# Attention layers of a transformer on one core: two heads to a column of the q and k stacks, a second product for the causal mask of the maxima, and GpSimd for the second standardisation

## The chip, the core and the metric

The kernel runs on one core of one Trainium2 chip. The core has five engines that work beside each other: TensorE (PE, with its weight loads shown apart as PEld), VectorE (DVE), ScalarE (ACT), GpSimd (POOL) and SyncE (SP), which here only issues transfers. The metric is the device time of one execution in microseconds, less is better.

## The reference, cut to what matters

The program is an adaptive layer norm around a four-layer transformer (16 sequences of 512 tokens, 128 features, 16 heads of 8 features, causal mask and ALiBi slopes), followed by a mixture of experts. The change touches only the attention of the transformer and the layer norm behind it.

```
def mha(x, mask, Wi, bi, Wo, bo):            # x: (16, 512, 128), H = 16 heads, HD = 8
    qkv = x @ Wi.T + bi
    q, k, v = jnp.split(qkv, 3, axis=-1)     # each reshaped to (B, H, T, HD)
    scores = jnp.einsum('bhqd,bhkd->bhqk', q, k) / math.sqrt(HD)
    scores = scores + mask[None]             # causal: -inf above the diagonal; ALiBi: slope * distance
    attn = jax.nn.softmax(scores, axis=-1)
    out = jnp.einsum('bhqk,bhkd->bhqd', attn, v)
    return out.transpose(0, 2, 1, 3).reshape(B, T, D) @ Wo.T + bo

for i in range(L):                           # L = 4
    xn = layer_norm(x, ln1_w[i], ln1_b[i])
    x = x + mha(xn, mask, ...)
    xn = layer_norm(x, ln2_w[i], ln2_b[i])   # "the second layer norm" below
    h = jax.nn.gelu(xn @ ffn1_w[i].T + ffn1_b[i], approximate=False)
    x = x + (h @ ffn2_w[i].T + ffn2_b[i])
```

## The kernel before

The program has three parts that follow one another: modulation_program (to about 79 us), transformer_program (to about 3510 us) and experts_program. The transformer is a run of 64 steps, one for each layer and sequence. They are software-pipelined by hand: `body(k, u)` is written once for every engine, is called for one iteration after the other, and in each iteration works on five neighbouring steps at once. Offset 3 is the load of the rows, offset 2 the first layer norm, q, k and the filling of the stacks, offset 1 the row maxima of the scores, offset 0 the exponentials and the weighted values, offset -1 the projection, the second layer norm and the feed-forward.

**The order.** An iteration has 16 slots. A slot of PE is: the transposed scores for the exponentials of a group of four heads (`scores_for_exp`, twice, called T below; slots 0, 4, 8 and 12 are the widest, 2 heads x 512 columns each, then 384, 256 and 128), the weighted values of the slot two before (`weighted_values`, pv), and between them the tiles of the table WORK: 44 score tiles for the maxima (S below, `SCORE_COUNTS` a slot) and 19 other tiles by the table MISC (q in slot 6, k in 8, v in 9, ln2T in 11, ffn1 in 12, ffn2 in 13 to 15, and so on). All tiles of WORK rotate over three PSUM banks `W`; PE waits for the reader of the bank's tile before (`bank_free`, L343 and others), and each engine works strictly in its written order.

**The stacks.** q and k are split into three bf16 parts and written through DRAM into q_stack and k_stack, 128 partitions x 16 heads x 512 columns, one column of rows per head: 48 rows of parts, 2 rows of maxima (in q), 3 of ALiBi, and then constant rows: from row 96 fifteen rows that make the mask of T (KSTEP = 111), from row 111 sixteen rows that make the causal mask of S. So a T product takes 111 rows where it crosses the diagonal and 96 elsewhere, an S product 128 and 96 (`KROW`), and each diagonal block is a product of its own:

```
for rows, k0, k1 in ((KROW, 0, i * P), (P, i * P, width)):     # S, one head
    if k1 > k0:
        last = nc.tensor.matmul(out[:, m * width + k0:m * width + k1], QS[p][0:rows, h, i * P:(i + 1) * P],
                                KS[p][0:rows, h, k0:k1], start=True, stop=True)
```

DVE reduces each S tile to negated maxima (`nmax`, L529); after eight heads they are split in two bf16 parts, transposed on PE (mT0, mT1), copied by DVE to nmT and written by two transfers into the two rows of q_stack that T reads (`maxima`, L240). Since S uses the same rows, `refill` writes zeros there (L232).

**The second layer norm.** In slot 7 PE projects, DVE adds the residual and takes mean and variance (var2). POOL raises the variance to the power -1/2 in slot 8 (rs2, L657), DVE standardises at the head of its slot 10 (`standardise`, L519, four instructions), PE transposes in slot 11 (ln2T, L376), ACT scales it into xnT2 and the feed-forward starts in slot 12. POOL also masks the diagonal of the exponentials in each slot (L628 and L630; pv of two slots later waits for it), makes the rest parts of q and k in slots 7 to 10 (`rest` L615, `low` L620), standardises the first layer norm in slots 0 to 3 (L643) and adds biases (xb, x1b).

## Time and profile before

| | |
|---|---|
| median of 3 runs | 4059.33 us (4057.58 to 4060.58) |
| the profiled execution, its own time | 4056.38 us |
| its span | 4054.7 us |
| PE busy | 3541.7 us, 87% |
| PE weight loads | 2175.6 us, 54% |
| DVE busy | 2918.2 us, 72% |
| ACT busy | 2258.5 us, 56% |
| POOL busy | 1657.6 us, 41% |
| mean granted TensorE clock | 0.954 of 2.4 GHz |
| DMA, mean share of its 16 engines | about 34% |

The shares are means over three very different parts. The transformer takes most of the span, and in its steady state the iterations repeat; so a change inside an iteration counts some 62 times, and the place to read is one iteration: where PE waits in it, for whom, and at what clock PE then runs. A busy PE is not a PE at its peak.

### The profile page before, as it was taken

How to read it: one execution, taken by the hardware profiler on the slowest of the kernel's cores; microseconds unless marked ns; L12 is line 12 of the kernel's file. 1: busy time of each engine (PE TensorE's matmuls, PEld its weight loads, DVE VectorE, ACT ScalarE, POOL GpSimd, SP SyncE). 2: the span in 40 equal slices, each digit the busy share in tenths (PEclk: the TensorE clock that was granted, in tenths of full speed). 3: DMA queues.
4: the chain of work that ended last, by engine and by line, in shares of the span. 5: the costliest groups of instructions: out<-in, count | busy, mean ns of one | idle time of the engine just before them, and what ended most of it. 6: DMA issues, size and time to landing. Idle time of an engine off the chain costs nothing. (4 is left out here: it accounts for less than half of the span.)

```text
span 4054.7 us, 85065 instructions
## 1 busy us (share of the span) xinstructions
PE 3541.7 (87%) x30724; PEld 2175.6 (54%) x30724; DVE 2918.2 (72%) x7352; ACT 2258.5 (56%) x3443; POOL 1657.6 (41%) x2965
## 2 busy tenths in 40 slices
PE   0589989898998989899999899998989899599999
PEld 0255555555555555555555555555555555377776
DVE  5477777777777777777777777777777776277776
ACT  0256666666666666666666666666666666333333
POOL 3344444444444444444444444444444443111110
PEclk9999999999999999999999999999999999799999
DMA  5333333333333333333333333333333332111110
GB/s 157 81 82 84 84 84 84 84 84 84 76 80 81 81 79 84 84 84 84 83 82 80 79 82 84 84 84 84 84 84 84 76 79 60 51 32 32 31 31 19
DMA packets 181344, 309.27 MB, mean 76 GB/s; under 512 B 32904, under 2 KB 130576, under 8 KB 168096
## 3 DMA queue, kind: packets, MB, share of 16 engines
q1 hardware_dynamic: 180960, 304.23, 33.6%
q8 instruction: 232, 3.80, 0.4%
q14 instruction: 152, 1.25, 0.1%
HBM read 224.39 MB, written 75.55 MB: 74 GB/s over the span
## 5 line engine op out<-in xcount | busy, mean ns | idle before, releaser
L529 DVE TENSOR_REDUCE nmax<-work 128x1 f32<-128x384 f32 (+3 forms) x2816 | 1705.1, 637 | 699.0 <-PE work L343 682.5
L418 ACT ACTIVATE probsT<-scoresT 128x1024 f32<-128x1024 f32 (+3 forms) x2048 | 1377.8, 705 | 993.7 <-PE scoresT L308 989.5
L343 PE MATMUL work<-k_stack,q_stack 128*128 128x128 bf16 (+3 forms) x7168 | 1038.6, 249 | 316.3 <-DVE nmax L529 257.4
L343 PEld LDWEIGHTS work<-k_stack,q_stack 128*128 128x128 bf16 (+1 forms) x7168 | 498.6, 98 | 1008.5 <-DVE nmax L529 514.8
L308 PE MATMUL scoresT<-q_stack,k_stack 111*128 111x128 bf16 (+3 forms) x7168 | 939.3, 250 | 11.6 <-DMA q_stack<-nmT 8.9
L628 POOL TENSOR_TENSOR words<-words 1x1 f32<-1x1 f32 x1024 | 188.6, 184 | 1753.4 <-ACT probsT L418 1745.3
L324 PE MATMUL pv<-probsT,v_padded 128*32 128x512 f32 (+3 forms) x8192 | 809.9, 469 | 0.3 <-POOL probsT L630 0.2
L308 PEld LDWEIGHTS scoresT<-q_stack,k_stack 111*128 111x128 bf16 (+1 forms) x7168 | 582.4, 101 | 205.8 <-issue 94.8
L630 POOL TENSOR_SCALAR_AFFINE_SELECT probsT<-probsT 128x512 f32<-128x512 f32 x1024 | 641.7, 627 | 0.0
L519 DVE TENSOR_SCALAR xh<-x,mv,rs 128x128 f32<-128x128 f32 x256 | 311.3, 1275 | 4.0 <-POOL rs L657 4.0
L385 PE MATMUL work<-w_of,hT 128*128 128x128 f32 x2048 | 284.6, 282 | 20.3 <-ACT hT L457 20.0
L957 PEld LDWEIGHTS expert_ps<-w_e,hidden 128*128 128x128 f32 x2048 | 242.7, 192 | 71.0 <-ACT hidden L1037 32.0
L324 PEld LDWEIGHTS pv<-probsT,v_padded 128*32 128x32 f32 x8192 | 164.7, 110 | 208.8 <-issue 148.8
L385 PEld LDWEIGHTS work<-w_of,hT 128*128 128x128 f32 x2048 | 248.5, 192 | 36.6 <-issue 30.2
L380 PE MATMUL work<-xnT,w_of 128*128 128x512 f32 x512 | 264.6, 620 | 2.3 <-ACT xnT L450 1.0
L957 PE MATMUL expert_ps<-w_e,hidden 128*128 128x128 f32 x2048 | 250.6, 277 | 4.9 <-ACT hidden L1037 3.5
L949 PE MATMUL hidden_ps<-h2T,w_e 128*128 128x512 f32 x512 | 243.9, 604 | 0.0
L1037 ACT ACTIVATE hidden<-hidden_ps,b_e 128x512 f32<-128x512 f32 x256 | 159.5, 682 | 150.7 <-PE hidden_ps L949 150.7
L457 ACT ACTIVATE hT<-work,w_of 128x512 f32<-128x512 f32 x256 | 170.4, 686 | 65.5 <-PE work L380 64.4
L643 POOL TENSOR_SCALAR xh<-x_ln,mv,rs 128x128 f32<-128x128 f32 x256 | 201.8, 788 | 0.1
L1161 DVE SCALAR_TENSOR_TENSOR acc<-expert_ps,gates,acc 128x128 f32<-128x128 f32 x448 | 125.9, 343 | 91.1 <-PE expert_ps L957 86.9
L1195 POOL TENSOR_TENSOR rs_e<-mv_e,nhalf_e 128x4 f32<-128x4 f32 x16 | 18.0, 1123 | 395.3 <-DVE mv_e L1057 395.3
(125 smaller groups left out, 3329.2 us busy)
## 6 DMA issues: line engine op xcount, KB each, us to landing
parts_dram<-parts SPq DMA_DIRECT2D x128, 384.0 KB, 2.8
w_of<-wof_dram SPq DMA_DIRECT2D x64, 707.0 KB, 9.0
q_stack<-parts_dram SPq DMA_DIRECT2D x128, 192.0 KB
k_stack<-parts_dram SPq DMA_DIRECT2D x128, 192.0 KB
x_ln<-residual_stream SPq DMA_DIRECT2D x64, 256.0 KB, 7.4
q_stack<-parts_dram SPq DMA_DIRECT2D x128, 128.0 KB
k_stack<-parts_dram SPq DMA_DIRECT2D x128, 128.0 KB
x_res<-residual_stream SPq DMA_DIRECT2D x64, 256.0 KB, 7.3
```

The costliest lines, as they stand in the source:

```text
L308: last = nc.tensor.matmul(ST[v][:, a, q0 - j * P:q1 - j * P], KS[p][0:rows, h, j * P:(j + 1) * P], QS[p][0:rows, h, q0:q1], start=True, st ...
L324: last = nc.tensor.matmul(PV[32 * a:32 * a + 32, j * P:T], Vp[p][:, j, 4 * r + a, :], PT[:, j, a, 0:T - j * P], start=(s in (0, 12)), stop ...
L343: last = nc.tensor.matmul(out[:, m * width + k0:m * width + k1], QS[p][0:rows, h, i * P:(i + 1) * P], KS[p][0:rows, h, k0:k1], start=True, ...
L380: last = nc.tensor.matmul(out[:, :], wof[p][:, (2 + c) * D:(3 + c) * D], xnT2[:, :], start=True, stop=True)
L385: last = nc.tensor.matmul(out[:, 0:P], hT[:, c, b * P:(b + 1) * P], wof[p][:, (6 + c) * D:(7 + c) * D], start=(c == 0), stop=(c == 3))
L418: nc.scalar.activation(PT[:, j, 2 * v:2 * v + 2, 0:width], ST[v][:, :, 0:width], ACT.Exp).then_inc(exp_done, 1)
L519: last = nc.vector.tensor_scalar(dst[:, b, :], src[:, b, :], mv[:, b, 0:1], rs[:, b:b + 1], ALU.subtract, ALU.mult)
L529: nc.vector.tensor_reduce(nmax[:, h:h + len(heads), i], src[:, 0:len(heads) * (i + 1) * P].rearrange("p (h c) -> p h c", h=len(heads)), AX ...
L630: nc.gpsimd.affine_select(out=blk, in_=blk, pattern=[[0, 4], [1, P]], compare_op=ALU.is_ge, fill=0.0, base=0, channel_multiplier=-1).then_ ...
L643: last = nc.gpsimd.tensor_scalar(xh1[:, s, :], x_ln[u % 2][:, s, :], mv1[:, s, 0:1], rs1[:, s:s + 1], ALU.subtract, ALU.mult)
L949: last = nc.tensor.matmul(hp[e % 2][:, c, :], w1[:, e, c * P:(c + 1) * P], h2T[u][:, :], start=True, stop=True)
L957: last = nc.tensor.matmul(op[e % 2][:, t, :], hs[e % 2][:, c, t * P:(t + 1) * P], w2[:, e, c, :], start=(c == 0), stop=(c == EH - 1))
```

## The change

**Stacks.** Two heads (an even and an odd one, e = 0 and 1) now share a column of the stacks, which become 128 x 8 pairs x 512: the even head has rows 0 to 63, the odd one rows 64 to 127. Of the 64 rows 48 hold parts, 3 ALiBi, 2 the maxima, and 11 (instead of 15) the steps of T's mask. Those 11 rows are made on the chip, by POOL in the tile `steps`, and loaded from there. The number of transfers for a refill of half a stack goes from 7 to 12, their runs in DRAM from 8 KB to 1 KB; the one of zeros is gone, since S no longer reads the rows of the maxima. Each writing of maxima is four transfers in place of two.

**T.** A product takes the 64 rows of one head and its whole width, so two products in place of four for a group (rows 0 to 63 into one PSUM bank, rows 64 to 127 into the other).

**S.** A tile holds heads of one parity. Each head is one product of 51 rows over the whole width; then one product of `q_mask` and `k_mask` (64 rows, loaded once) adds the causal mask to the diagonal blocks of the tile. There are 44 tiles, as before, in another order of widths, with the parities alternating.

**The second layer norm.** POOL standardises right behind its power, two row blocks in slot 8 and two in slot 9; DVE's `standardise` and the semaphore between them are gone. POOL's x1b goes from slot 8 to slot 11.

```diff
+            step, group = STEP_ROW - M_ROW, GROUP_ROW - M_ROW + P // 8
+            sp.wait_ge(mask_init, 1)
+            sp.wait_ge(steps_init, 2)
+            for e in range(2):
+                top = HALF * e
+                for p in range(2):
+                    sp.dma_start(QS[p][top + M_ROW:top + MAX_ROWS, :, :], qc_d[2:5].rearrange("r (m e) t -> e r m t", e=2)[e]).then_inc(const_in, 16)
...
             def refill(k, u, g):
 
-                n, p, hs = at(k, u, 2), u % 2, slice(8 * g, 8 * g + 8)
-                for qk, stack in ((0, QS[p]), (1, KS[p])):
-                    for row, part, count in ((0, 0, 3), (24, 1 if qk else 0, 2), (40, 2 if qk else 0, 1)):
-                        src = scr[p][qk, part:part + count].rearrange("c (d h) t -> (c d) h t", h=H)[:, hs, :]
-                        sp.dma_start(stack[row:row + 8 * count, hs, :], src).then_inc(stack_in[g][p], 16)
-                sp.dma_start(QS[p][M_ROW:M_ROW + 2, hs, :], zero2[:, :].rearrange("p (h t) -> p h t", t=T)).then_inc(stack_in[g][p], 16)
+                p, ms = u % 2, slice(4 * g, 4 * g + 4)
+                for e in range(2):
+                    for qk, stack in ((0, QS[p]), (1, KS[p])):
+                        for row, part, count in ((0, 0, 3), (24, 1 if qk else 0, 2), (40, 2 if qk else 0, 1)):
+                            src = scr[p][qk, part:part + count].rearrange("c (d m e) t -> e (c d) m t", m=PAIRS, e=2)[e, :, ms, :]
+                            sp.dma_start(stack[HALF * e + row:HALF * e + row + 8 * count, ms, :], src).then_inc(stack_in[g][p], 16)
...
-                for a in range(2):
-                    h = 4 * r + 2 * v + a
-                    for rows, q0, q1 in ((KSTEP, j * P, (j + 1) * P), (KROW, (j + 1) * P, T)):
-                        if q1 > q0:
-                            last = nc.tensor.matmul(ST[v][:, a, q0 - j * P:q1 - j * P], KS[p][0:rows, h, j * P:(j + 1) * P],
-                                                    QS[p][0:rows, h, q0:q1], start=True, stop=True)
+                m = 2 * r + v
+                for e in range(2):
+                    rows = slice(HALF * e, HALF * (e + 1))
+                    last = nc.tensor.matmul(ST[v][:, e, 0:T - j * P], KS[p][rows, m, j * P:(j + 1) * P], QS[p][rows, m, j * P:T],
+                                            start=True, stop=True)
...
+                    width, count, top = (i + 1) * P, len(ms), HALF * e
+                    for c, m in enumerate(ms):
+                        nc.tensor.matmul(out[:, c * width:(c + 1) * width], QS[p][top:top + MAX_ROWS, 4 * o + m, i * P:width],
+                                         KS[p][top:top + MAX_ROWS, 4 * o + m, 0:width], start=(c == 0), stop=False, skip_group_check=True)
+                    diagonal = out[:, 0:count * width].rearrange("p (c w) -> p c w", w=width)[:, :, i * P:width]
+                    last = nc.tensor.matmul(diagonal, q_mask[top:top + HALF, :], k_mask[top:top + HALF, 0:count, :],
+                                            start=False, stop=True, skip_group_check=True)
...
-                    if s == 10 and active(k, u, -1):
-                        n = at(k, u, -1)
-                        need(dve, pow2, 1, n, 1)
-                        need(dve, ready["ln2T"], 1, n, 0)
-                        standardise(x1, mv2, rs2, xh2, xh2_done)
...
+            nc.gpsimd.memset(steps[:, 0, :, :], -2.0 ** 17)
+            nc.gpsimd.memset(steps[:, 1, :, :], 1.0)
+            pool.drain()
+            gap = -(-T // (STEPS + 1))
+            nc.gpsimd.affine_select(out=steps[:, 0, :, :], in_=steps[:, 0, :, :], pattern=[[0, PAIRS], [-1, T]], compare_op=ALU.is_ge, fill=0.0,
+                                    base=gap - 1, channel_multiplier=gap).then_inc(steps_init, 1)
...
-                        need(pool, xh2_done, 1, n, 0)
-                        nc.gpsimd.tensor_tensor(rs2[:, :], mv2[:, :, 1], nhalf[:, :], ALU.pow).then_inc(pow2, 1)
+                        need(pool, ready["ln2T"], 1, n, 0)
+                        nc.gpsimd.tensor_tensor(rs2[:, :], mv2[:, :, 1], nhalf[:, :], ALU.pow)
+                        pool.drain()
+                    if s in (8, 9) and active(k, u, -1):
+                        for b in (2 * (s - 8), 2 * (s - 8) + 1):
+                            last = nc.gpsimd.tensor_scalar(xh2[:, b, :], x1[:, b, :], mv2[:, b, 0:1], rs2[:, b:b + 1], ALU.subtract, ALU.mult)
+                        if s == 9:
+                            last.then_inc(xh2_done, 1)
+                    if s == 11 and active(k, u, -1):
+                        n, p = at(k, u, -1), (u - 1) % 2
                         need(pool, read["ffn2_3"], 1, n, 0)
                         nc.gpsimd.tensor_tensor(x1b[:, :, :], x1[:, :, :], wof[p][:, 10 * D:11 * D].unsqueeze(1).to_broadcast([P, TB, D]),
```

PE's order in slot 9 of a steady iteration, before (L343 is S, L308 is T, L357 is v, L324 is pv; the shape is that of the product's output):

```order
L343 MATMUL work<-k_stack,q_stack 128x256 [waits score_read]
L343 MATMUL work<-k_stack,q_stack 128x128
L308 MATMUL scoresT<-q_stack,k_stack 128x128 [waits exp_done]
L308 MATMUL scoresT<-q_stack,k_stack 128x256
L308 MATMUL scoresT<-q_stack,k_stack 128x128
L308 MATMUL scoresT<-q_stack,k_stack 128x256
L357 MATMUL work<-w_v,xnT 128x128 [waits wv_in0,k_read]
L357 MATMUL work<-w_v,xnT 128x128 x3
L324 MATMUL pv<-probsT,v_padded 32x128 [waits masked]
```

and in the changed kernel (L361 is S, L364 its mask, L329 T, L378 v, L345 pv):

```order
L361 MATMUL work<-k_stack,q_stack 128x256 [waits score_read]
L361 MATMUL work<-k_stack,q_stack 128x256
L364 MATMUL work<-k_mask,q_mask 128x2x128
L329 MATMUL scoresT<-q_stack,k_stack 128x384 [waits exp_done]
L329 MATMUL scoresT<-q_stack,k_stack 128x384
L378 MATMUL work<-w_v,xnT 128x128 [waits wv_in0,k_read]
L378 MATMUL work<-w_v,xnT 128x128 x3
L345 MATMUL pv<-probsT,v_padded 32x128 [waits masked]
```

The places of T, v and pv are the same; T has half as many products, the S tile (another width, since the order of widths differs) has the mask behind it.

POOL's order in slots 8 to 10, before (L628 and L630 are the mask of the exponentials, L657 the power, L659 x1b, L615 and L620 the rest parts):

```order
L657 TENSOR_TENSOR rs<-mv,nhalf 128x4 [waits xh2_done,var2]
L659 TENSOR_TENSOR x1b<-x,w_of 128x512 [waits ffn2_3_read]
L620 TENSOR_TENSOR parts<-qk_rest,parts 128x512 [waits mid_done]
L628 TENSOR_TENSOR words<-words 1x1 [waits exp_done]
L630 AFFINE_SELECT probsT<-probsT 128x4x128
L615 TENSOR_TENSOR qk_rest<-qk,parts 128x512 [waits high_done]
L628 TENSOR_TENSOR words<-words 1x1 [waits exp_done]
L630 AFFINE_SELECT probsT<-probsT 128x4x128
L620 TENSOR_TENSOR parts<-qk_rest,parts 128x512 [waits mid_done]
```

and in the changed kernel (L677 the power, L681 the standardisation, L648 and L650 the mask, L635 and L640 the rest parts):

```order
L677 TENSOR_TENSOR rs<-mv,nhalf 128x4 [waits ln2T_ready,var2]
L681 TENSOR_SCALAR xh<-x,mv,rs 128x128 x2
L640 TENSOR_TENSOR parts<-qk_rest,parts 128x512 [waits mid_done]
L648 TENSOR_TENSOR words<-words 1x1 [waits exp_done]
L650 AFFINE_SELECT probsT<-probsT 128x4x128
L681 TENSOR_SCALAR xh<-x,mv,rs 128x128 x2
L635 TENSOR_TENSOR qk_rest<-qk,parts 128x512 [waits high_done]
L648 TENSOR_TENSOR words<-words 1x1 [waits exp_done]
L650 AFFINE_SELECT probsT<-probsT 128x4x128
L640 TENSOR_TENSOR parts<-qk_rest,parts 128x512 [waits mid_done]
```

The second pair of the standardisation, which ln2T waits for, stands behind a rest part and the mask of slot 9; x1b follows behind the next mask.

## Rows read from the trace of the kernel before

**Rows 1.** Busy time by engine, granted clock, DMA share, in two iterations.

```profile
core 0: us, PE busy (x) PEld busy (x) DVE busy (x) ACT busy (x) POOL busy (x), PEclk, DMA share, GB/s
1448.90:1500.69 51.79, 46.57 (x434) 27.93 (x435) 38.85 (x90) 32.40 (x49) 24.46 (x45) 0.97 0.34 83
...
1552.48:1604.27 51.79, 47.71 (x434) 28.41 (x434) 38.44 (x89) 32.51 (x49) 24.46 (x45) 0.93 0.35 83
```

**Rows 2.** Waits in all steady iterations: us in total, times, longest.

```profile
PE work L343 <- DVE nmax L529: 250.0, 66, 4.1
```

**Rows 3.** PE in order of time: start, us, what, [idle before <- releaser].

```profile
1500.69 0.61 PE L343 MATMUL work<-k_stack,q_stack 96*128 96x384 bf16 x2 [4.06 <-DVE nmax L529]
...
1501.30 1.06 PE L376 MATMUL work<-ident,xh 128*128 128x128 f32 x4
...
1504.14 1.06 PE L308 MATMUL scoresT<-q_stack,k_stack 111*128 111x128 bf16 x8
...
1520.74 0.61 PE L308 MATMUL scoresT<-q_stack,k_stack 111*128 111x128 bf16 x4
...
1540.94 0.61 PE L308 MATMUL scoresT<-q_stack,k_stack 111*128 111x128 bf16 x4
```

**Rows 4.** DVE in order of time, slot 10 of the same iteration.

```profile
1546.97 4.99 DVE L519 TENSOR_SCALAR xh<-x,mv,rs 128x128 f32<-128x128 f32 x4
```

**Rows 5.** POOL in order of time, slots 8 and 9 of the same iteration.

```profile
1544.41 1.02 POOL L657 TENSOR_TENSOR rs<-mv,nhalf 128x4 f32<-128x4 f32 x1
1545.41 1.27 POOL L659 TENSOR_TENSOR x1b<-x,w_of 128x512 f32<-128x512 f32 x1
1546.65 1.16 POOL L620 TENSOR_TENSOR parts<-qk_rest,parts 128x512 bf16<-128x512 f32 x1
...
1548.52 1.14 POOL L615 TENSOR_TENSOR qk_rest<-qk,parts 128x512 f32<-128x512 f32 x1
```

**Rows 6.** The page's costliest groups: busy us, mean ns, idle before.

```profile
L630 POOL TENSOR_SCALAR_AFFINE_SELECT probsT<-probsT 128x512 f32<-128x512 f32 x1024 | 641.7, 627 | 0.0
...
L643 POOL TENSOR_SCALAR xh<-x_ln,mv,rs 128x128 f32<-128x128 f32 x256 | 201.8, 788 | 0.1
```

**Rows 7.** PE in the last iterations, where POOL has less to do.

```profile
3417.46 0.39 PE L343 MATMUL work<-k_stack,q_stack 96*128 96x384 bf16 x2 [1.31 <-DVE nmax L529]
...
3417.80 0.61 PE L376 MATMUL work<-ident,xh 128*128 128x128 f32 x4
...
3419.36 1.05 PE L308 MATMUL scoresT<-q_stack,k_stack 111*128 111x128 bf16 x8
...
3460.13 1.09 PE L376 MATMUL work<-ident,xh 128*128 128x128 f32 x4 [2.53 <-DVE xh L519]
```

**Rows 8.** PE in order of time, where it runs without a wait.

```profile
1525.87 0.40 PE L343 MATMUL work<-k_stack,q_stack 96*128 96x384 bf16 x2
1526.20 1.07 PE L324 MATMUL pv<-probsT,v_padded 128*32 128x512 f32 x8
1527.19 0.39 PE L343 MATMUL work<-k_stack,q_stack 96*128 96x384 bf16 x2
1527.43 0.28 PE L308 MATMUL scoresT<-q_stack,k_stack 111*128 111x128 bf16 x2
...
1535.73 1.07 PE L353 MATMUL work<-xnT,w_qk 128*128 128x512 f32 x2
1536.64 0.40 PE L308 MATMUL scoresT<-q_stack,k_stack 111*128 111x128 bf16 x4
1536.88 0.38 PE L343 MATMUL work<-k_stack,q_stack 96*128 96x384 bf16 x2
```

**Rows 9.** SP's issues in order of time: start, us to issue.

```profile
1506.27 1.23 SPq L240 DMA_DIRECT2D q_stack<-nmT  x2
...
1555.14 1.07 SPq L231 DMA_DIRECT2D q_stack<-parts_dram  x3
```

**Rows 10.** The page's DMA issues: count, KB each, us to landing.

```profile
q_stack<-nmT SPq DMA_DIRECT2D x256, 8.0 KB, 6.5
```

**Rows 11.** DVE's first work of the transformer.

```profile
105.38 0.87 DVE L510 BATCH_NORM_STATS2 st<-x_ln 128x6 f32<-128x128 f32 x4 [19.12 <-DMA x_ln<-residual_stream]
```

More of the change, by code:

```diff
@@ L41 @@
 BANKS = 3
-SCORE_TILES = [(0, (0, 1, 2, 3)), (1, (0, 1)), (1, (2, 3))] + [(i, (a,)) for i in (2, 3) for a in range(4)]
-NSCORE = len(SCORE_TILES) * QUADS
+PAIRS = H // 2
+HALF = P // 2
+MAX_ROWS = M_ROW + 3
+STEP_ROWS = MAX_ROWS + 2
+STEPS = HALF - STEP_ROWS
+OCTET_TILES = [(i, ms, e) for i, groups in ((0, [(0, 1, 2, 3)]), (1, [(0, 1), (2, 3)]), (2, [(0,), (1,), (2,), (3,)]),
+                                            (3, [(0,), (1,), (2,), (3,)])) for ms in groups for e in range(2)]
+SCORE_TILES = [(o, *tile) for o in range(2) for tile in OCTET_TILES]
+NSCORE = len(SCORE_TILES)
 MISC = {2: [("mT1", 0)], 3: [("oT0", -1), ("oT1", -1)], 5: [("onT", -1), ("ln1T", 2)], 6: [("q", 2)],
@@ L110, in transformer_program @@
         wof = two("w_of", [P, WOF])
-        QS = two("q_stack", [P, H, T], BF16)
-        KS = two("k_stack", [P, H, T], BF16)
+        QS = two("q_stack", [P, PAIRS, T], BF16)
+        KS = two("k_stack", [P, PAIRS, T], BF16)
+        q_mask = sb("q_mask", [P, P], BF16)
+        k_mask = sb("k_mask", [P, 4, P], BF16)
+        steps = sb("steps", [STEPS, 2, PAIRS, T], BF16)
         Vp = two("v_padded", [P, TB, H, VOCT])
@@ L130, in transformer_program @@
         parts = sb("parts", [P, 2, 3, T], BF16)
[L131 to L133 removed]
+        nmax = sb("nmax", [P, 2, 4, 2, TB])
+        nm_p = two("nm_parts", [P, 4, 2, 4, TB], BF16)
         nmT = two("nmT", [64, P], BF16)
@@ L515, in stats @@
                 nc.vector.tensor_scalar(mv[:, :, 1], mv[:, :, 1], EPS, None, ALU.add).then_inc(done, 1)
-            def standardise(src, mv, rs, dst, done):
-                for b in range(TB):
-                    last = nc.vector.tensor_scalar(dst[:, b, :], src[:, b, :], mv[:, b, 0:1], rs[:, b:b + 1], ALU.subtract, ALU.mult)
-                last.then_inc(done, 1)
             def work(k, u, w):
@@ L525, in work @@
                 if name == "score":
-                    quad, (i, heads) = t // len(SCORE_TILES), SCORE_TILES[t % len(SCORE_TILES)]
-                    h = 4 * quad + heads[0]
+                    o, i, ms, e = SCORE_TILES[t]
                     need(dve, ready["score"], NSCORE, n, t + 1)
-                    nc.vector.tensor_reduce(nmax[:, h:h + len(heads), i], src[:, 0:len(heads) * (i + 1) * P].rearrange(
-                        "p (h c) -> p h c", h=len(heads)), AX.X, ALU.max, negate=True).then_inc(read["score"], 1)
+                    count, width = len(ms), (i + 1) * P
+                    nc.vector.tensor_reduce(nmax[:, o, ms[0]:ms[0] + count, e, i], src[:, 0:count * width].rearrange(
+                        "p (m c) -> p m c", m=count), AX.X, ALU.max, negate=True).then_inc(read["score"], 1)
                 elif name == "v":
```

62 lines of the change are left out of this document (30 added, 32 removed).

## The prediction

> **What bounds the kernel now.** I read first the windows of two iterations: both last 51.79 us, although one has a granted clock of 0.97 and the other of 0.93 [rows 1]. PE is busy for about 47 of it, DVE for 39, ACT for 32, POOL for 24. So PE is the nearest to a bound, but the period is not its sum of work: there is a hole of some 4 us, and lost clock in one place costs nothing at the end. The waits name the hole: PE's S tiles wait for the maxima of DVE, 250.0 us in 66 times, longest 4.1 [rows 2], that is once in each of some 62 iterations. In order of time it is one idle stretch of 4.06 us before 1500.69, in slot 10 [rows 3]. Why DVE is late there is in its own row: four standardisations in 4.99 us from 1546.97 [rows 4], during which it reads no score bank; with three banks PE stands still. After the hole PE runs slower: ln2T shows 1.06 us here.
>
> For the sum I cut the period at four starts of PE [rows 3]: T of slot 8 at 1540.94, ln2T at 1501.30 (one period later 1553.09), T of slot 12 at 1504.14, T of slot 0 at 1520.74. The stretches are **A**, slot 8 to ln2T, 12.15 us; **B1**, ln2T to slot 12, 2.84; **B2**, slot 12 to slot 0, 16.60; **C**, slot 0 to slot 8, 20.20. Together 51.79.
>
> **The second standardisation (A).** DVE loses 4.99 us and the hole's cause goes. What is late next is POOL, since ln2T now waits for it. POOL's power starts at 1544.41 and ends its turn at 1545.41; the rest part and the mask of slot 9 take from 1546.65 to 1548.52, 1.87 us, whatever stands ahead [rows 5]. Four row blocks on POOL cost 0.788 us each, by the same instruction on the same shape in the first layer norm [rows 6]. So: 1545.41 + 1.58 (two blocks) + 1.87 + 1.58 = 1550.44, and 0.15 for the drain and the semaphores (an estimate) give 1550.6. A becomes 1550.6 - 1540.94 = 9.66 us. PE alone would get there in 12.15 - 4.06 = 8.1, less a few tenths for the half-speed S tile ahead of ln2T; so some 1.6 to 1.9 us of the hole stay, with POOL named in place of DVE, and what PE's work in slots 8 to 11 gains or loses does not count unless it grows by that much. The masks of slots 9 and 10 come later too, but x1b (1.27 us) has made way, and pv asks for them two slots later: nothing.
>
> **The clock (B1).** From ln2T to slot 12 it takes 2.84 us after the idle 4.06. In a late iteration the idle time is 1.31, ln2T shows 0.61 instead of 1.06, and the stretch lasts 3419.36 - 3417.80 = 1.56 [rows 7]. After 2.53 us of idle time, though, ln2T shows 1.09 again, so at 1.2 in place of 2.4 GHz. I expect a wait of 1.6 to 1.9, nearer to 1.31, and take full clock: B1 = 1.56, plus one more change of shape (below), 1.66.
>
> **T.** Its columns stay, 512 of them take 0.24 us from 1536.64 to 1536.88 [rows 8]. The question is whether the products on rows 0 to 63 and 64 to 127 run beside each other. No row shows that. Bounds: not at all, T costs what it did; wholly, half. The nearest row is pv: four heads of 512 columns, each in 32 columns of the array, take 1526.20 to 1527.19, 0.99 us, while one fp32 product of that width takes 1535.73 to 1536.64, 0.91. So parts of the array do run beside one another, and I take the half: groups of 1024, 768 and 512 columns save 0.19, 0.13 and 0.09 us, the last width nothing, two groups a slot, so 0.82 us per four slots: -1.6 in C, -0.8 in B2.
>
> **S.** The 20480 columns of an iteration stay; the masks add 8192. In C stand 25 tiles with 5120 mask columns, 2.4 us at the same 0.24 per 512; in B2 12 tiles with 128 each, 0.7. As parities alternate, a mask can run beside the next tile's main product, but often a tile of another shape or a wait for the bank stands between: between 0 and all of it I take half, +1.2 in C and +0.35 in B2. The split at the diagonal goes, worth a few hundredths.
>
> **Changes of shape.** An S tile of 512 columns takes 0.24 us ahead of T (1527.19 to 1527.43), 0.33 ahead of pv (1525.87 to 1526.20), and pv itself 0.99 against 0.91: about 0.09 us each time PE goes from products of 128 rows by 128 columns to 32-column ones or back [rows 8]. In the changed kernel T and S are 64-row products, so the 19 other tiles break the run as well. By PE's written order I count 60 changes an iteration in place of 32: 11 more in C, 4 in A, 13 in B2. At 0.09: +1.0 in C, +1.2 in B2. The ends are 0 and twice this; nearest is the price of pv. The Trainium skill, "TensorEngine Tiling (Array Packing)", Key Properties, speaks against this part: changing the tiling mode drains the engine, while different tiles load and multiply independently. Its rule and the rows of pv agree on both; it states no price for the drain, and without it the sum would be the second rival's.
>
> **Sum.** A 9.66 + B1 1.66 + B2 16.60 - 0.8 + 0.35 + 1.2 = 17.35 + C 20.20 - 1.6 + 1.2 + 1.0 = 20.8; together 49.4, that is 2.4 less than 51.79. Times 62: -147 us.
>
> **The refill.** Half a stack is 12 issues at 1.07 / 3 = 0.36 us, 4.3 in place of 2.5 and the zeros; its maxima four at 1.23 / 2 = 0.62, 2.5 in place of 1.23 [rows 9]. On SP's queue the maxima stand behind the refill, and T of slot 0 waits for them. The refill's start was 1555.14 - 1540.94 = 14.2 us after slot 8; POOL's last rest part ends 4 x 0.788 + 0.15 - 1.27 = 2.0 later, so 16.2; the last maxima are issued at 16.2 + 4.3 + 2.5 = 23.0 and land 6.5 us later by the page's median [rows 10], 29.5. T of slot 0 is due at 9.66 + 1.66 + 17.35 = 28.7. That is even within my error; most of the 6.5 was the refill ahead of them in the queue, which now has more time, so I add nothing. The refill's runs of 1 KB instead of 8 have no row.
>
> **The start.** Before, the first rows are ready at 105.38, after a wait of 19.12 for the load behind the constants [rows 11]. Now POOL first fills and selects `steps`: two selections of 4096 elements, eight times the mask's 627 ns [rows 6], 10 us, and two fills; then 26 transfers of 0.36. Against this the constants shrink. Between 0 and +20 us I take +8, once.
>
> The profiled execution took 4056.38 us, 3 less than the median of the runs. 4056.4 - 147 + 8 = **3917 us**.
>
> **Rivals.** (1) *The clock stays low after the shorter wait*: B1 is 2.84, the period 50.6 to 50.7, 62 x 1.1 saved: 3997. For it speaks the row with 2.53 idle, against it the one with 1.31. Chance 0.15. (2) *Going between 64 and 128 rows costs nothing*: 2.2 less a period, 47.2: 3781; only pv's shape has a price in the trace. Chance 0.17. (3) *The two halves of the array do not run beside one another*, so the change does not bring what the packing is for: T keeps its time, masks are added whole, and each break costs: C = 20.2 + 2.4 + 1.0 = 23.6, B2 = 16.6 + 0.7 + 1.2 = 18.5, with 9.66 + 1.66 a period of 53.4, 1.6 more: 4056 + 100 + 8 = 4165, slower. It decides as soon as T's pairs take over 0.8 of the time of the four products. pv's row speaks against it; that it packs columns, not rows, for it. Chance 0.15. (4) *The transfers become the bound*: if the small runs make the maxima land 2 us later than the 29.5 above, T of slot 0 starts at 31.5 instead of 28.7, the period is 31.5 + 20.8 = 52.3, 0.5 over the old one, and the time 4056 + 31 + 8 = 4095, slower. Against it: the DMA engines are busy for a third of the time [rows 1]. Chance 0.11.
>
> **How the numbers follow.** The forecast has 0.42. The range 3770 to 4110 takes in rivals 1 and 2 and most of 4 and leaves 3 out. Faster by over 0.2% (about what a measurement of this kernel can tell from no change): the forecast, 1, 2 and a little of 4, less some for what I have not seen: 0.76. Within: 0.05. Slower: rival 3 and part of 4, 0.19.
>
> **What would show it.** Right: periods near 49.4; in slot 11 ln2T waits some 1.7 us for POOL; no idle stretch of 4 us for nmax; T pairs of 512 columns starting within hundredths of each other; about 0.1 us at each change between 64 and 128 rows. Wrong: T's two products one after the other; ln2T still above 1 us; T of slot 0 waiting for a transfer; DVE or ACT named as the releaser of PE's longest wait. A POOL block of over 1 us would lengthen A by four times the excess.

## The result and the profile after

The changed kernel takes 4017.8 us (median of 4 runs, 4016.3 to 4020.1) against 4059.9, a ratio of 0.990 (95% interval 0.988 to 0.992). It is faster, by 42 us (1.0%, clear of the spread of the runs) where 139 were forecast. The profiled execution took 4020.1 us (span 4018.4) against 4056.4.

The windows of two iterations, to be read beside [rows 1]:

```profile
core 0: us, PE busy (x) PEld busy (x) DVE busy (x) ACT busy (x) POOL busy (x), PEclk, DMA share, GB/s
1507.08:1558.29 51.21, 47.48 (x387) 21.49 (x384) 34.64 (x86) 31.91 (x49) 27.84 (x51) 0.93 0.28 83
1558.29:1609.50 51.21, 47.51 (x388) 21.50 (x385) 34.62 (x86) 31.91 (x49) 27.54 (x50) 0.93 0.27 83
```

The period is 51.21 us, not the forecast 49.4. DVE has 4 us less to do and POOL 3 us more, as it should be; but PE is as busy as before with 47 fewer products, at a granted clock of 0.93. So work has gone, and time has come back; the windows below and e1 show that it came back at the lower clock. The waits of PE name the same engine as the forecast did; DVE, at 250.0 us in [rows 2], is no longer at the head:

```profile
PE work L397 <- POOL xh L681: 165.4, 64, 7.0
...
PE work L361 <- DVE nmax L546: 14.2, 20, 2.3
```

PE in order of time at the four cuts of the forecast, with the two ffn1 rows (L401) behind them:

```profile
1507.08 0.39 PE L329 MATMUL scoresT<-q_stack,k_stack 64*128 64x512 bf16 x1
...
1527.52 0.39 PE L329 MATMUL scoresT<-q_stack,k_stack 64*128 64x512 bf16 x1
...
1537.49 0.63 PE L397 MATMUL work<-ident,xh 128*128 128x128 f32 x4 [2.56 <-POOL xh L681]
1538.05 0.85 PE L345 MATMUL pv<-probsT,v_padded 128*32 128x384 f32 x8
...
1539.47 1.04 PE L329 MATMUL scoresT<-q_stack,k_stack 64*128 64x512 bf16 x4
...
1541.98 2.07 PE L401 MATMUL work<-xnT,w_of 128*128 128x512 f32 x2
...
1544.52 1.72 PE L401 MATMUL work<-xnT,w_of 128*128 128x512 f32 x2
...
1558.29 0.39 PE L329 MATMUL scoresT<-q_stack,k_stack 64*128 64x512 bf16 x1
```

| stretch | before | forecast | after |
|---|---|---|---|
| C, slot 0 to slot 8 | 20.20 | 20.8 | 20.44 |
| A, slot 8 to ln2T | 12.15 | 9.66 | 9.97 |
| B1, ln2T to slot 12 | 2.84 | 1.66 | 1.98 |
| B2, slot 12 to slot 0 | 16.60 | 17.35 | 18.82 |

A and C are near the forecast. The loss is in B1 and B2: ln2T itself runs at full clock (0.63), but T of slot 12 and the first ffn1 product take 1.04 and 2.07 us, where e1 below, at full clock, has 0.66 and 1.12. The windows of after show the granted clock there; the stop (the idle time of PE ahead of ln2T) is 2.56 us, and the clock falls about 1.5 us behind its end and stays at half, 1.2 GHz, until about 1545.6:

```profile
1537.49:1539.00 1.51, 1.51 (x13) 0.66 (x14) 0.00 (x0) 0.49 (x1) 1.51 (x3) 0.97 0.05 11
1539.00:1542.00 3.00, 2.92 (x17) 0.56 (x15) 2.43 (x10) 3.00 (x6) 2.93 (x5) 0.50 0.21 72
1542.00:1545.60 3.60, 3.60 (x7) 1.10 (x6) 1.45 (x3) 2.15 (x3) 1.14 (x3) 0.50 0.60 195
1546.00:1549.00 3.00, 2.97 (x11) 1.00 (x10) 0.56 (x1) 1.86 (x3) 0.00 (x0) 1.00 0.67 166
```

In the kernel before, after the longer stop of 4.06 us [rows 3], it was half for some 3 us in the iteration of [rows 3]:

```profile
1501.00:1504.00 3.00, 3.00 (x17) 1.29 (x16) 1.03 (x2) 1.16 (x2) 0.77 (x2) 0.50 0.67 236
1504.50:1508.00 3.50, 3.50 (x25) 1.46 (x22) 3.14 (x12) 3.14 (x3) 0.77 (x2) 1.00 0.82 111
```

One iteration later, after the same stop, it was half for nearly 7 us, and T of slot 12 took 1.91 us in place of 1.06. First the window, then PE in order of time; its last line is where the iteration after that one starts:

```profile
1552.00:1558.60 6.60, 6.12 (x34) 2.68 (x34) 3.84 (x14) 2.67 (x4) 0.77 (x2) 0.50 0.76 184
```

```profile
1555.93 1.91 PE L308 MATMUL scoresT<-q_stack,k_stack 111*128 111x128 bf16 x8
...
1604.72 0.61 PE L343 MATMUL work<-k_stack,q_stack 96*128 96x384 bf16 x2 [4.05 <-DVE nmax L529]
```

So the iteration with the longer half clock lasts 1604.72 - 1552.48 = 52.24 us and the one ahead of it 51.79; the second window of [rows 1] ends before its iteration does. Over 58 iterations of each kernel (the third to the sixtieth), half clock lasts 4.9 us an iteration before (3 to 4 us in 33 of them, about 7 in 25) and 6.9 after (about 7 in 56, 10 in 2).

So three questions: is it the clock that ate the gain; what is each part of the change worth; and why does the clock come back so late.

### The profile page after: what moved, and what is told of

Its sections match the earlier page's. It is cut to its first block and busy times, and to the rows that moved or that the text cites. A ratio compares the mean times of both kernels' runs of the same rounds, so it can differ in the third digit from the quotient of the medians.

```text
span 4018.4 us, 79333 instructions
## 1 busy us (share of the span) xinstructions
PE 3576.2 (89%) x27396; PEld 1750.0 (44%) x27396; DVE 2652.7 (66%) x7097; ACT 2228.2 (55%) x3443; POOL 1868.4 (46%) x3225
## 5 line engine op out<-in xcount | busy, mean ns | idle before, releaser
L361 PE MATMUL work<-k_stack,q_stack 51*128 51x128 bf16 (+3 forms) x4096 | 900.1, 310 | 56.2 <-ACT xnT L454 17.7
L648 POOL TENSOR_TENSOR words<-words 1x1 f32<-1x1 f32 x1024 | 188.7, 184 | 1502.1 <-ACT probsT L439 1493.8
L329 PE MATMUL scoresT<-q_stack,k_stack 64*128 64x512 bf16 (+3 forms) x4096 | 832.3, 316 | 9.3 <-ACT probsT L439 5.5
L345 PE MATMUL pv<-probsT,v_padded 128*32 128x512 f32 (+3 forms) x8192 | 795.7, 462 | 0.4 <-issue 0.3
L361 PEld LDWEIGHTS work<-k_stack,q_stack 51*128 51x128 bf16 x4096 | 281.6, 94 | 852.9 <-issue 440.1
L650 POOL TENSOR_SCALAR_AFFINE_SELECT probsT<-probsT 128x512 f32<-128x512 f32 x1024 | 642.3, 627 | 0.0
L364 PE MATMUL work<-k_mask,q_mask 64*128 64x128 bf16 (+2 forms) x2816 | 621.5, 250 | 0.0
L329 PEld LDWEIGHTS scoresT<-q_stack,k_stack 64*128 64x128 bf16 x4096 | 282.3, 94 | 253.4 <-issue 121.1
L401 PE MATMUL work<-xnT,w_of 128*128 128x512 f32 x512 | 368.2, 833 | 1.0 <-ACT xnT L471 1.0
L345 PEld LDWEIGHTS pv<-probsT,v_padded 128*32 128x32 f32 x8192 | 164.1, 110 | 256.0 <-issue 226.0
L364 PEld LDWEIGHTS work<-k_mask,q_mask 64*128 64x128 bf16 x2816 | 254.3, 97 | 34.0 <-issue 0.3
L490 ACT ACTIVATE parts<-qk_rest 128x512 bf16<-128x512 f32 x128 | 81.2, 634 | 259.2 <-POOL qk_rest L635 259.2
L681 POOL TENSOR_SCALAR xh<-x,mv,rs 128x128 f32<-128x128 f32 x256 | 201.3, 789 | 11.5 <-issue 11.5
```

The source lines that it names most:

```text
L329: last = nc.tensor.matmul(ST[v][:, e, 0:T - j * P], KS[p][rows, m, j * P:(j + 1) * P], QS[p][rows, m, j * P:T], start=True, stop=True)
L345: last = nc.tensor.matmul(PV[32 * a:32 * a + 32, j * P:T], Vp[p][:, j, 4 * r + a, :], PT[:, j, a, 0:T - j * P], start=(s in (0, 12)), stop ...
L361: nc.tensor.matmul(out[:, c * width:(c + 1) * width], QS[p][top:top + MAX_ROWS, 4 * o + m, i * P:width], KS[p][top:top + MAX_ROWS, 4 * o + ...
L364: last = nc.tensor.matmul(diagonal, q_mask[top:top + HALF, :], k_mask[top:top + HALF, 0:count, :], start=False, stop=True, skip_group_chec ...
L401: last = nc.tensor.matmul(out[:, :], wof[p][:, (2 + c) * D:(3 + c) * D], xnT2[:, :], start=True, stop=True)
L650: nc.gpsimd.affine_select(out=blk, in_=blk, pattern=[[0, 4], [1, P]], compare_op=ALU.is_ge, fill=0.0, base=0, channel_multiplier=-1).then_ ...
```

## The experiments

| kernel | us | ratio to before | period of most iterations |
|---|---|---|---|
| before | 4059.9 | | 51.5 to 52.3 |
| after | 4017.8 | 0.988 to 0.992 | 51.20 |
| e1_fill: after, PE kept busy ahead of ln2T | 3899.1 | 0.960 to 0.963 | 49.26 |
| e2_dve: after, standardisation on DVE | 4216.9 | 1.038 to 1.042 | 54.6 |
| e3_pool: before, standardisation on GpSimd | 3913.5 | 0.963 to 0.966 | 48.7 to 50.8 |
| e4_act: after, standardisation on ScalarE | 3770.1 | 0.928 to 0.931 | 47.13 |
| e5_old_act: before, standardisation on ScalarE | 3747.3 | 0.923 to 0.926 | 46.89 |
| e6_one_half: e4, T's pair on one half | 3873.4 | 0.953 to 0.957 | 48.5 to 50.1 |
| e7_mask2: e4, masks twice | 3851.5 | 0.948 to 0.951 | 48.35 |
| e8_order: after, four blocks in slot 8 | 4012.8 | 0.988 to 0.991 | 51.20 |
| e9_rows128: e2, T on 128 rows | 4445.7 | 1.093 to 1.097 | 57.0 to 58.9 |
| e10_longer: e3, one more block | 3977.2 | 0.978 to 0.982 | 49.8 to 51.5 |
| e11_low: after, rest part later | 4014.5 | 0.987 to 0.991 | 51.20 |
| e12_d128: after, 8 products on 128 rows | 4107.9 | 1.011 to 1.014 | 52.0 to 53.6 |
| e13_d64: after, 8 products on 64 rows | 4226.5 | 1.040 to 1.043 | 54.6 |

**Does the clock eat the gain? (e1_fill)** Ten products whose result is overwritten (FILL) stand in ln2T's tile, where PE would wait for POOL.

```diff
+                    for _ in range(FILL):
+                        nc.tensor.matmul(out[:, :], q_mask[:, :], k_mask[:, :, :], start=True, stop=True, skip_group_check=True)
                     need(pe, xh2_done, 1, n, 1)
```

> The changed kernel, and ahead of ln2T's wait for GpSimd ten products of the constant masks (128 rows, 512 columns each) into the bank that ln2T overwrites anyway; nothing that is computed changes. In the changed kernel PE idles 2.56 us there, the granted clock is 0.50 for about 7 us afterwards, and slot 12 to slot 0 takes 18.8 us. My theory: the idle time costs the clock, and the slow clock costs the stretch. Then ln2T still starts when GpSimd is done, the clock stays near 1.0, slot 12 to slot 0 falls to 17.0 to 17.5, the period from 51.2 to 49.4 to 49.8, the time to 3915 to 3945. Rival: the stretch is long because of the breaks between 64-row and 128-row products and of ScalarE's Gelu chain, and the clock hides behind that chain: time within 10 us of 4018.

3899.1 us, 119 less than after, by added work alone, and a little under the range expected. PE in order of time:

```profile
1536.27 2.33 PE L397 MATMUL work<-k_mask,q_mask 128*128 128x512 bf16 x10
1538.79 0.65 PE L400 MATMUL work<-ident,xh 128*128 128x128 f32 x4 [0.19 <-POOL xh L684]
...
1540.85 0.66 PE L330 MATMUL scoresT<-q_stack,k_stack 64*128 64x512 bf16 x4 [0.30 <-ACT probsT L442]
...
1542.34 1.12 PE L404 MATMUL work<-xnT,w_of 128*128 128x512 f32 x2
```

ln2T starts no earlier than POOL allows, and still T of slot 12 takes 0.66 instead of 1.04, ffn1 1.12 instead of 2.07. In none of the 58 iterations does the clock fall. It is the clock: 1.94 us of the period. At full clock the period is 49.26, where the forecast had 49.4.

**The two halves of the change apart (e2_dve, e3_pool).** e2 gives `standardise` and pow2 back to DVE and keeps the layout; e3 is the kernel before with the two POOL edits of the diff (blocks behind the power, x1b in slot 11) alone.

> The changed kernel with the second standardisation back on VectorE in slot 10, as before: what remains of the change is the stacks, the packed products and the mask product. By my sum the layout alone gives about nothing in PE's work (T saves 2.4 us an iteration, masks and breaks add about 3 to 4), so the hole of 4 us for the maxima is back and the time is 4050 to 4130. Rival: the layout alone brings the gain, and the move to GpSimd brings nothing: 4000 to 4030.

> The kernel before with only the second standardisation on GpSimd, as in the change; old stacks, old products. My theory: the hole for the maxima (4.06 us) becomes a wait of about 2 us of ln2T for GpSimd, the clock falls as it does in the changed kernel, and PE has no more breaks than before: 50.3 to 51.0 us an iteration, 3955 to 4010. If the wait alone set the period, as much as in the changed kernel: 4005 to 4020.

Both missed, on opposite sides: the layout alone costs 160 us, GpSimd alone gains 143, more than the whole change. In e2 the hole for nmax is back (4.31 us), and the half clock behind it lasts 10 us, in 56 of 58 iterations, as e2's windows show:

```profile
1504.11:1514.00 9.89, 9.89 (x38) 3.02 (x38) 4.09 (x15) 5.07 (x6) 1.53 (x4) 0.50 0.60 161
1514.20:1517.00 2.80, 2.80 (x10) 0.99 (x10) 0.56 (x1) 1.54 (x3) 0.00 (x0) 1.00 0.04 9
```

In e3 PE stops for 2.00 us in nearly every iteration, but what follows differs. In this one the clock does not fall; T and ffn1 run at full clock:

```profile
1542.01 0.63 PE L376 MATMUL work<-ident,xh 128*128 128x128 f32 x4 [2.00 <-POOL xh L651]
...
1545.78 1.07 PE L380 MATMUL work<-xnT,w_of 128*128 128x512 f32 x2
```

In the next one, behind the same stop, it does; PE in order of time, then the window:

```profile
1590.67 0.63 PE L376 MATMUL work<-ident,xh 128*128 128x128 f32 x4 [2.00 <-POOL xh L651]
1592.64 1.89 PE L308 MATMUL scoresT<-q_stack,k_stack 111*128 111x128 bf16 x8
```

```profile
1592.20:1595.20 3.00, 2.98 (x18) 1.10 (x16) 2.39 (x10) 2.76 (x6) 2.93 (x5) 0.50 0.22 76
```

Of 58 iterations of e3 the clock stays full in 12, is half for 3 to 4 us in 31 and for about 7 in 15. So the clock is not safe at a stop of 2.00 us; the expectation of e10 below was written from the iteration with full clock.

**The layout where no clock is lost (e4_act, e5_old_act).** ScalarE standardises in slot 10, between its two exponentials (SLOT 10, PIECE 0; four instructions, 1.65 us), from the negated mean times the root that GpSimd makes. e4 does it on the new layout, e5 on the old.

```diff
+                        if piece == PIECE and s == SLOT and active(k, u, -1):
+                            for b in range(TB):
+                                last = nc.scalar.activation(xh2[:, b, :], x1[:, b, :], ACT.Identity, bias=nmr2[:, b:b + 1], scale=rs2[:, b:b + 1])
```

> The changed kernel with the second standardisation on ScalarE in slot 10 (scale and bias per row; VectorE negates the mean, GpSimd makes the product of mean and root). ScalarE idles 4.2 us there in the changed kernel, and GpSimd is free of 3.15 us. My theory: ln2T waits less than 0.8 us, the clock stays near 1.0, slot 8 to ln2T falls from 9.97 to 7.6 to 8.3 us, slot 12 to slot 0 from 18.8 to 17.0 to 17.5, and the period from 51.2 to 47 to 48: 3750 to 3830. Rival, that breaks and the Gelu chain set slots 12 to 15: only the wait goes, 3890 to 3930.

> The kernel before (old stacks, old products) with the same ScalarE standardisation as in the run with 3770 us; so what differs from that run is the layout alone, with TensorE at full clock in both. Theory A, the layout costs a little by itself: its stretch C was measured at 20.4 against 20.2, which over a whole period is about 0.5 us, and the start 8 us: 3770 - 31 - 8 = 3730 (3690 to 3755); period 46.6. By the terms of the forecast (T -2.4, masks and changes of shape +3.7 a period) it would be 3770 - 80 - 8 = 3680. Theory B, the layout is a gain where no clock is lost, because T's halved time then shows: 3800 to 3830, period 47.6 or more.

3770.1 and 3747.3: with PE's longest stop near ln2T down to some 1.0 us (e4) and 0.6 (e5), the clock falls in none of the 58 iterations of either run, the gain is several times larger on either layout, and theory A holds on the layout. One period of e4, and one of e5:

```profile
1500.14:1547.27 47.13, 44.56 (x388) 20.98 (x385) 33.71 (x87) 33.29 (x53) 24.54 (x47) 1.00 0.31 90
```

```profile
1502.66:1549.54 46.88, 45.14 (x436) 27.40 (x435) 33.95 (x86) 33.59 (x54) 24.55 (x47) 1.00 0.41 91
```

At a clock of 1.00 throughout, the new layout gives PE 0.6 us less work and a period 0.24 longer. So even there it is not a gain: 0.24 x 62 = 15 us, and the rest of the 23 is about the start's 8.6 (below). e5 is the fastest kernel of this study, 7.6% under the kernel before.

**T's pair and the mask (e6_one_half, e7_mask2).** On e4: `rows = slice(0, HALF)` for both products of T; each mask product issued twice.

> The run with 3770 us (new layout, ScalarE standardises) with both T products of a pair on rows 0 to 63, so the odd heads' scores are left out and nothing of a pair can run side by side; columns, shapes and order stay. Theory A, the halves run side by side and this is worth what the forecast took: 10240 columns an iteration at 0.24 us per 512 no longer overlap, 4.8 us if all of it shows, 2.4 if half stays covered by S of the other parity: 3770 + 62 x 2.4 to 4.8 = 3920 to 4070. Theory B, the overlap is worth little because T waits for the exponentials and S fills the gaps: under 3800.

> The run with 3770 us with each mask product of S issued twice (the second adds the same large negative number once more to the same places). So one mask product's price is measured by itself: 8192 columns an iteration, 3.8 us whole. Theory A (as the forecast took it), half is covered: +1.9 a period, 3890 (3850 to 3930). Theory B, they run beside the next tile of the other half wholly: 3770 to 3795. Theory C, they add whole: 4000.

e6 is 103 us slower (1.7 us for each of 62 iterations; the mean periods alone differ by 1.5): less than both ends of theory A, but not nothing. Two products of 512 columns in e4, one of each half, and in e6, both on one:

```profile
1510.00 0.39 PE L331 MATMUL scoresT<-q_stack,k_stack 64*128 64x512 bf16 x2
```

```profile
1513.84 0.60 PE L331 MATMUL scoresT<-q_stack,k_stack 64*128 64x512 bf16 x2
```

Side by side the two take what one takes, one behind the other 0.60. So the halves do run beside each other, as the forecast took them to. The Trainium skill, "TensorEngine Tiling (Array Packing)", Key Properties, says that different tiles load and multiply in parallel; the rows agree. e7 is 81 us slower, 1.3 us an iteration (1.2 by the periods) for one set of masks, between theories A and B.

**What the stop consists of (e8_order, e11_low).** Both shorten ln2T's wait without added work: e8 does all four blocks in slot 8 (the first piece below), e11 moves the rest part of slot 8 behind the second pair, ahead of that of slot 9 (the second piece).

```diff
-                    if s in (8, 9) and active(k, u, -1):
-                        for b in (2 * (s - 8), 2 * (s - 8) + 1):
+                    if s == 8 and active(k, u, -1):
+                        for b in range(TB):
...
+                        if s == 9:
+                            low(k, u, 0)
```

> The changed kernel with all four standardisation blocks on GpSimd in slot 8, ahead of the rest part; nothing else. So ln2T's wait falls from 2.56 us to about 1.0 without added work. Theory A, the length of PE's stop decides whether the clock falls: full clock in slots 11 and 12, ln2T .63, ffn1 1.1, and the period is that with the added products (49.3) less 1.4 of wait, 47.9: 3813 (3780 to 3840). Theory B, the clock falls all the same (64-row T, not the wait): only the 1.5 us of the wait is gained, 3925. Theory C, GpSimd's rest parts come later by 1.6 and with them ScalarE's and the refill: T of slot 0 waits, 3900 or more at full clock.

> The changed kernel with GpSimd's rest part of slot 8 (1.15 us) moved behind the second pair of blocks; nothing else. ln2T's wait falls from 2.56 to 1.4, and the masks do not come later. Theory A, at 1.4 the clock stays: 4018 - 62 x (1.15 + 2.0) = 3823 (3790 to 3850). Theory B, on the new layout it falls at 1.4 as well: 4018 - 62 x 1.15 = 3947. Theory C, as when all four blocks came first, other waits come in its place (pv for a mask, T for an exponential): 4000 or more.

Neither gained anything: 4012.8 and 4014.5, for e11 its theory C, for e8 none of the three as written. PE in e8, then in e11:

```profile
1530.38 0.63 PE L397 MATMUL work<-ident,xh 128*128 128x128 f32 x4 [0.66 <-POOL xh L681]
1532.15 0.85 PE L345 MATMUL pv<-probsT,v_padded 128*32 128x384 f32 x8 [1.15 <-POOL probsT L650]
...
1534.21 1.03 PE L329 MATMUL scoresT<-q_stack,k_stack 64*128 64x512 bf16 x4 [0.89 <-ACT probsT L439]
```

```profile
1534.46 0.63 PE L397 MATMUL work<-ident,xh 128*128 128x128 f32 x4 [1.44 <-POOL xh L681]
...
1537.55 1.04 PE L329 MATMUL scoresT<-q_stack,k_stack 64*128 64x512 bf16 x4 [1.35 <-ACT probsT L439]
```

The stop is split, 0.66 + 1.15 + 0.89 = 2.70 and 1.44 + 1.35 = 2.79 in place of 2.56, and the clock falls as before (T 1.03, 1.04), half for about 7 us in 58 and 56 of 58 iterations, although no single one of these stops is as long as e3's 2.00. Why T waits for ScalarE is in ScalarE's own row, of after and then of e11:

```profile
1538.51 0.63 ACT L490 ACTIVATE parts<-qk_rest 128x512 bf16<-128x512 f32 x1 [4.21 <-POOL qk_rest L635]
```

```profile
1536.59 0.63 ACT L490 ACTIVATE parts<-qk_rest 128x512 bf16<-128x512 f32 x1 [4.21 <-POOL qk_rest L635]
```

ScalarE stands 4.2 us for POOL's rest part, with the exponentials of slots 11 and 12 queued behind. So another order of POOL's work moves the wait to another place. That all of this work, from the power to that rest part, sets the sum of the stops is read from these waits; the one run that shortens it is e4, where POOL's standardisation is gone and the long stop with it.

**What brings the clock back (e9_rows128, e10_longer, e12_d128, e13_d64).** e9 tried T on all rows in e2, `rows = slice(0, P)`.

> The run in which VectorE standardises on the new layout (4217 us, the same hole as in the kernel before, but half clock for 10 us after it instead of 3), with every T product on all 128 rows of the stacks, so it computes the sum of two heads' scores in place of each head's. Columns, order and S stay. Theory A, it is T on 64 rows that keeps the clock low after the hole: with 128 rows it comes back in slot 12 as before, half clock for 3 to 5 us, some 3 us of the period saved, less 1.7 for the side by side that is lost: 4217 - 62 x 1.3 = 4135 (4090 to 4170). Theory B, it is S, its masks or the changes of shape: half clock still for about 10 us and the side by side lost, 4320 to 4370.

4445.7, outside both theories: without the side by side the hole changed too (two stops, 0.87 and 1.69 us, for 4.31), and the time does not tell them apart. Its half clock was short, 3 to 4 us in 40 of 58 iterations, about 7 in 8 and none in 10. That speaks for the mechanism of theory A, but behind other stops. So a stop of the changed kernel's kind was made on the old layout (e10: one more block on GpSimd, into a spare tile):

> The kernel before with GpSimd's standardisation (3913 us, ln2T waits 2.00 us at full clock) and one more block on GpSimd, into a spare tile, ahead of the last two: the wait becomes 2.8, longer than the changed kernel's 2.56. Theory A, the length of the stop decides whether the clock falls, on either layout: ln2T 1.06, half clock for about 3 us: 3913 + 62 x (0.8 + 1.2) = 4037 (4010 to 4060). Theory B, the old layout keeps its clock through such a stop and the new one loses it: 3913 + 62 x 0.8 = 3962 (3950 to 3975).

PE in e10, and the windows behind the stop:

```profile
1516.52 1.09 PE L377 MATMUL work<-ident,xh 128*128 128x128 f32 x4 [2.80 <-POOL xh L652]
```

```profile
1517.00:1519.60 2.60, 2.60 (x15) 0.86 (x14) 0.00 (x0) 1.85 (x4) 2.53 (x6) 0.50 0.00 0
1520.00:1523.00 3.00, 3.00 (x23) 1.40 (x21) 2.59 (x12) 2.76 (x3) 2.19 (x4) 1.00 0.75 262
```

In this iteration it is back within some 3 us. The time, 3977.2, lies outside both ranges, and neither theory holds as written, since both took e3's clock for full. Counted over 58 iterations of each kernel:

| kernel | layout | stops near ln2T, us | no half clock | 3 to 4 us | about 7 us | 10 us or more |
|---|---|---|---|---|---|---|
| before | old | 4.06 | 0 | 33 | 25 | 0 |
| e3 | old | 2.00 | 12 | 31 | 15 | 0 |
| e10 | old | 2.80 | 1 | 32 | 25 | 0 |
| after | new | 2.56 | 0 | 0 | 56 | 2 |
| e2 | new | 4.31 | 0 | 0 | 2 | 56 |
| e8 | new | 0.66, 1.15, 0.89 | 0 | 0 | 58 | 0 |
| e11 | new | 1.44, 1.35 | 1 | 0 | 56 | 1 |
| e9 | new, T on 128 rows | 0.87, 1.69 | 10 | 40 | 8 | 0 |

Longer stops are followed by a fall more often on the old layout (46 of 58 at 2.00 us, 57 at 2.80), but one stop's length does not decide it: e8 and e11 fall with shorter ones. What decides it within e3, behind one and the same stop, no run shows.

How long the clock stays down differs with the layout in one comparison at the same place: where it falls 0.8 to 1.0 us ahead of ln2T's start, it is half for 3 to 4 us in all 7 such iterations of before, for 10 in all 53 of e2, and for 3 to 4 again in 20 of 22 of e9, where T uses 128 rows. For the changed kernel itself this is not shown. There the fall comes 1.1 to 1.7 us behind ln2T's start in 57 of 58 iterations, and in e3 and e10, on the old layout, falls 1.3 to 1.6 us behind it last about 7 us as well, in 18 of 24.

The last pair adds eight products just behind the stop, which differ in their rows alone (R is 128 in e12, 64 in e13):

```diff
+                if s == 12 and v == 0:
+                    for _ in range(8):
+                        nc.tensor.matmul(ST[0][:, 0, 0:T], q_mask[0:R, :], k_mask[0:R, :, :].rearrange("p c q -> p (c q)"), start=True, stop=True)
```

> The changed kernel with 8 products of 512 columns on all 128 rows ahead of T of slot 12, that is just behind the stop, at the place where the clock falls (their result is overwritten by T's). They add 1.9 us of columns at full clock. Theory A, what PE does behind the stop decides how long the clock stays low, and products on all rows bring it back as in the kernel before: half clock for 3 to 4 us instead of 6.6, so 1.6 us come back for 1.9 added: 4018 + 62 x 0.3 = 4040 (4000 to 4090). Theory B, the rows don't matter: half clock as long as in the run with 64 rows, and the same time as that run within 20 us.

> The same 8 products at the same place, of the same 512 columns, on rows 0 to 63 only. Theory A (rows in use decide how long the clock stays low): half clock for 6 us or more, so the products cost up to 3.8 us: 4018 + 62 x 2.5 to 3.8 = 4170 to 4250, over 100 us above the run with 128 rows. Theory B: as the run with 128 rows, within 20 us.

Stop and added products in e12, and its windows behind them; then the same of e13, where T's products stand between the eight:

```profile
1524.60 0.63 PE L400 MATMUL work<-ident,xh 128*128 128x128 f32 x4 [2.55 <-POOL xh L684]
...
1526.89 2.86 PE L329 MATMUL scoresT<-k_mask,q_mask 128*128 128x512 bf16 x8
```

```profile
1525.60:1528.80 3.20, 3.20 (x15) 0.87 (x8) 1.71 (x9) 1.85 (x4) 3.13 (x6) 0.50 0.10 34
1529.00:1533.00 4.00, 4.00 (x23) 1.22 (x22) 1.49 (x3) 2.81 (x3) 1.27 (x3) 1.00 0.57 196
```

```profile
1513.93 0.63 PE L400 MATMUL work<-ident,xh 128*128 128x128 f32 x4 [2.53 <-POOL xh L684]
...
1515.89 2.74 PE L329 MATMUL scoresT<-k_mask,q_mask 64*128 64x512 bf16 x6
```

```profile
1515.50:1525.60 10.10, 9.99 (x30) 2.77 (x28) 3.99 (x12) 5.18 (x8) 4.01 (x7) 0.50 0.45 137
1526.00:1530.00 4.00, 3.62 (x18) 1.82 (x18) 1.11 (x2) 2.98 (x4) 0.00 (x0) 1.00 0.18 39
```

The same stop (2.55 and 2.53), count and columns, and the edit at the same place: with 128 rows half clock for some 3.4 us in the iteration shown, with 64 rows for 10, and 119 us between the two. e12 has 3 to 4 us in 32 of 58 iterations and about 7 in 26, those in which the clock falls earlier, 0.2 to 0.9 us ahead of ln2T's start, as here:

```profile
1471.03 1.08 PE L400 MATMUL work<-ident,xh 128*128 128x128 f32 x4 [2.55 <-POOL xh L684]
```

```profile
1471.00:1477.50 6.50, 6.47 (x22) 2.09 (x22) 1.89 (x10) 1.85 (x4) 4.86 (x7) 0.50 0.35 122
```

e13 has 10 us or more in 57, and its fall mostly comes 1.1 to 1.9 us behind that start, later than any of e12. So the pair differs in the place of the fall too. Even so, in e13 eight products on 64 rows right behind the fall did not bring the clock back, and in e12 the same on 128 rows did, as T's rows did between e2 and e9. The time of e12 was missed (4108 for 4040, in part by the 26 longer stretches), the difference was not.

## Why the prediction was wrong in size and right in direction

- **The clock (B1)** is the step that failed. It took a stop of 1.6 to 1.9 us and full clock. The stop was 2.56, and the clock fell in all 58 iterations counted. POOL ended 0.31 later than summed, and PE's own part of A was 9.97 - 2.56 = 7.4 us where the sum had 8.1, so the gain in slots 8 to 11, which the forecast declared not to count, went into a longer stop. Nor was the full clock safe at the length forecast: it rested on one late iteration with a stop of 1.31 [rows 7], and at 2.00 (e3) the clock fell in 46 of 58 iterations.
- **B2** carried no clock term at all, and there stands most of the loss: of the 1.74 us by which the period exceeds the four terms (they add up to 49.47, printed as 49.4), B2 has 1.47. The prediction had read from [rows 1] that lost clock costs nothing at the end, since both iterations last 51.79 us. That does not stand: the second, with more half clock, lasts 52.24, as shown above. Rival 1 named the fall, and at 3997 it came nearest to 4018; but it priced it in B1 alone, at 1.2 us, from an iteration in which the clock is back at slot 12; in 25 of 58 iterations of before it is half for about 7 us. e1 measured the whole: 1.94 us a period, 119 us, which is the forecast's error (101 us) and a little more. Why half clock lasts about 7 us in the changed kernel in every iteration stays open.
- **The second standardisation (A)** was right but for its 0.31 us: 9.97 for 9.66, the DVE hole gone, POOL the releaser. What was missed is who else waits for POOL: the list behind the moved work had masks, x1b and the refill in it, but not ScalarE's wait for the rest part (4.21 us idle), which stands ahead of the exponentials that T then waits for in e8 and e11.
- **T, S and the changes of shape.** The sum of the three was +1.35 us in B2 and C; at full clock e4 against e5 shows +0.24 for the whole period. By parts, in B2 and C as forecast and in the whole period as measured: the side by side is worth 1.7 (-2.4 taken), the masks cost 1.3 (1.55 taken). For 1024 columns it took 0.19 us of T's gain where half of its own 0.24 per 512 would be 0.24; e6 against e4 shows 0.21. What is left for the changes of shape and the waits, less whatever S gains by running beside the other half, is 0.24 + 1.7 - 1.3 = 0.6 by difference (2.2 taken); no run measured it alone, so the price of a change of shape is not shown. C alone came out at 20.44 for 20.8.
- **Rivals.** 2 did not come (47.2 was its period), though its mechanism, cheap changes of shape, is nearer to what was measured than the forecast's price: in e1, at full clock, the period is 49.26, because waits for ScalarE and DVE (0.30, 0.54 and 0.17 us in slots 12 and 13) stand where changes of shape were to stand. That e1 agrees with the forecast's 49.4 is thus partly luck. 3 is refuted by e6. 4 is refuted: no transfer stands among PE's longer steady waits, the maxima land 3.0 us after their issue by the median, 6.5 before [rows 10], and the DMA share fell.
- **The start** was right. The first rows are ready at 117.24 for 105.38 [rows 11], and the first S starts 8.6 us later, for +8 taken. The two selections were cheaper than summed (3.65 us each for about 5), the load stood longer behind the constants:

```profile
85.51 3.65 POOL L626 TENSOR_SCALAR_AFFINE_SELECT steps<-steps 11x4096 bf16<-11x4096 bf16 x1 [0.21 <-issue]
...
117.24 0.87 DVE L532 BATCH_NORM_STATS2 st<-x_ln 128x6 f32<-128x128 f32 x4 [33.62 <-DMA x_ln<-residual_stream]
```
